# Cross attention over 64 batches: sixteen slots for x and ctx in place of ten, loads ten batches ahead in place of seven

### Which function is being tuned?

```python
scores = jnp.einsum('brd,bfd->brf', H_real, H_fake)   # H_real = x (64, 512, 512)
weights = jax.nn.softmax(scores, axis=-1)             # H_fake = ctx_1024 (64, 77, 512)
context = jnp.einsum('brf,bfd->brd', weights, H_fake)
return H_real + context
```

### What does the change do?

Two constants change. UNROLL, the number of slots and of unrolled steps, goes from 10 to 16; AHEAD, how many batches a load runs ahead of the scores, goes from 7 to 10. Sixteen batches are thus loaded ahead of the first step instead of ten, and in step t the loads of batch t+10 wait for the store of batch t-6, where those of batch t+7 waited for the store of batch t-3. The steps peeled off go from 3 to 15, and the loop runs three times over 16 steps instead of six times over 10 (for SyncE twice and five times).

```diff
-UNROLL = 10
+UNROLL = 16
 Q = 32
 H = 64
-AHEAD = UNROLL - 3
+AHEAD = UNROLL - 6
```

### What did one profiled run look like?

The page is one execution under the profiler, slowest core; times in us unless marked ns, Lnnn a source line. Parts: engine busy times, 40 slices in busy tenths (PEclk is TensorE's granted clock), DMA queues, the critical chain, the costliest instruction groups (busy, mean ns, idle before and its releaser), DMA issues.

```text
span 382.1 us, 14042 instructions
## 1 busy us (share of the span) xinstructions
PE 343.5 (90%) x5132; PEld 294.9 (77%) x5132; DVE 336.5 (88%) x583; ACT 230.0 (60%) x769; POOL 134.1 (35%) x390
## 2 busy tenths in 40 slices
PE   8799999999999999999999999999999999999963
PEld 6687887778778788788788787877878878878842
DVE  1499999999999999999999999999999999999993
ACT  1666666665665756756666666566575665666650
POOL 1423433433432442442343343343244244234320
PEclk9999999999999999999999999999999999999995
DMA  7999899999999999999999999999999999999998
GB/s 239 418 413 409 285 422 399 407 382 360 388 383 366 364 359 378 383 372 415 395 403 389 376 401 394 405 405 392 404 385 384 349 342 352 400 364 376 404 410 257
DMA packets 32031, 144.52 MB, mean 378 GB/s; under 512 B 3216, under 2 KB 15504, under 8 KB 16016
## 3 DMA queue, kind: packets, MB, share of 16 engines
q1 hardware_dynamic: 32016, 144.32, 99.3%
HBM read 77.20 MB, written 67.11 MB: 378 GB/s over the span
## 4 chain that ended last, share of the span: by engine, by line
issue 65%; POOL 24%; PE 3%; DVE 2%; DMA 2%; POOLq 1%; SPq 1%; ACT 0%; DVEq 0%
POOL probs L219 12%; POOL ctx_cols L202 6%; POOL ctx_cols L204 4%; POOL ctx_cols L203 3%; DMA x_sb<-xT 2%; PE context L294 2%; DVE pT L379 1%; DVE x_sb L374 1%; PE scores L261 1%; PE pT_ps L281 1%; POOLq L209 1%; ACT pT L317 0%; SPq L159 0%; SPq L153 0%; DVE inv_sum L413 0%
## 5 line engine op out<-in xcount | busy, mean ns | idle before, releaser
L374 DVE TENSOR_TENSOR x_sb<-context,x_sb 128x512 f32<-128x512 f32 x256 | 170.6, 688 | 5.1 <-PE context L294 1.1
L219 POOL TENSOR_TENSOR probs<-exps,inv_sum 128x308 f32<-128x308 f32 (+2 forms) x192 | 82.8, 460 | 231.3 <-DVE inv_sum L413 231.3
L317 ACT ACTIVATE pT<-pT_ps 128x512 fp32r<-128x512 f32 (+1 forms) x128 | 76.2, 595 | 133.5 <-DVE pT L379 90.1
L261 PE MATMUL scores<-ctxT_sb,x_sb 128*64 128x77 f32 x4096 | 152.3, 231 | 1.4 <-DMA x_sb<-xT 1.4
L261 PEld LDWEIGHTS scores<-ctxT_sb,x_sb 128*64 128x64 f32 x4096 | 142.3, 136 | 12.8 <-issue 12.8
L294 PE MATMUL context<-pT,ctx 128*128 128x512 f32 x512 | 135.4, 407 | 3.7 <-DVE x_sb L374 3.7
L294 PEld LDWEIGHTS context<-pT,ctx 128*128 128x128 f32 x512 | 92.3, 191 | 21.1 <-issue 4.1
L379 DVE TENSOR_TENSOR pT<-pT_ps,pT 64x512 fp32r<-64x512 f32 (+1 forms) x128 | 88.5, 691 | 4.8 <-ACT pT L317 0.7
L345 ACT ACTIVATE exps<-scores,neg_max 128x77 f32<-128x77 f32 x256 | 79.7, 325 | 7.8 <-DVE neg_max L405 7.8
L317 ACT ACTIVATE ctx<-ctx_ps 128x512 fp32r<-128x512 f32 (+1 forms) x128 | 74.9, 585 | 0.8
L281 PE MATMUL pT_ps<-identity,probs 128*128 128x128 f32 x256 | 41.9, 286 | 26.6 <-POOL probs L219 26.6
(11 more groups left out here) (12 smaller groups left out, 7.8 us busy)
## 6 DMA issues: line engine op xcount, KB each, us to landing
x_sb<-xT SPq DMA_DIRECT2D x63, 1024.0 KB, 8.7
outT<-x_sb SPq DMA_DIRECT2D x62, 1024.0 KB, 10.4
ctxT_sb<-ctxT SPq DMA_DIRECT2D x64, 154.0 KB, 6.4
outT<-x_sb SPq DMA_DIRECT2D x8, 256.0 KB, 4.0
x_sb<-xT SPq DMA_DIRECT2D x4, 256.0 KB, 4.9
```

The lines of the kernel that those rows point to most:

```text
L219: last = nc.gpsimd.tensor_tensor(probs[b.parity][:, :, cols], source, scale.to_broadcast(list(source.shape)), ALU.mult)
L261: last = nc.tensor.matmul(tiles(scores[b.parity])[h, t, :], x_sb[b.slot][:, t, c, h], ctxT_sb[b.slot][:, c, :], start=(c == 0), stop=(c == ...
L317: return nc.scalar.activation(out, in_, ACT.Copy)
L374: nc.vector.tensor_tensor(x, context[c][:].rearrange("p (t r) -> p t r", t=T), x, ALU.add).then_inc(chunk_added, 1)
```

### What were the times without the change?

| what | value |
|---|---|
| time, median of 3 runs | 386.31 us (384.01 to 390.78) |
| profiled execution, its own time | 383.9 us |
| its span in the profile | 382.1 us |
| busy: TensorE matmul / weight load | 343.5 us (90%) / 294.9 us (77%) |
| busy: VectorE / ScalarE / GpSimd | 336.5 us (88%) / 230.0 us (60%) / 134.1 us (35%) |
| DMA | 144.52 MB, mean 378 GB/s |
| granted TensorE clock, mean | 0.987 of full |

### What happened to the run time?

The kernel now needs 5.0% more time.

| what | before | after |
|---|---|---|
| time, median | 385.16 us (4 runs) | 403.84 us (403.27 to 404.94, 4 runs) |
| ratio, with its 95% interval | | 1.050 (1.045 to 1.056) |
| span of the profiled execution | 382.1 us | 401.5 us |
| mean granted TensorE clock | 0.987 | 0.968 |

The forecast was 384.3 us with a range up to 389.0; the kernel became 5% slower.

What follows compares the result with a forecast made beforehand. Compute was taken to set the pace, 5.66 us a batch, with DMA nearly full but not stalling it. Last addition 377.4 plus store about 4 gave 382 us; the median, 386.3 less 2, gave 384.3 us, range 381.5 to 389.0.

Steps and rivals of the forecast that it cites:

- the reading of the turn of the loop: In the loop before, the chain advances one batch each 5.66 us and crosses the turn without a break.
- removes no byte and no compute: The change leaves traffic and work alone; it puts six more loads ahead of the first store and loosens loads' waits on stores.
- the strongest way to slower: At the kernel's end, deeper backlog holds stores; the last lands in 18.6 us instead of 4, about 397 us; slower chance 0.06.
- The guess that late loads make the long executions of before: Timed runs of the kernel before reach 390.8 us; these were taken for executions in which slipped loads stalled compute.
- The 2 us that the forecast took off the median: More margin for late loads should bring the median of timed runs from 386.3 us down by 2 us.

### Why was the prediction wrong?

**The main cause: the loop's body grew from 10 to 16 steps, and TensorE's instructions had to be fetched again at each jump back.** The change was meant for the slots, but one constant sets both the number of slots and the number of steps written out in the loop. With TensorE's steps written out and nothing else of the change touched, the time fell from 403.8 to 389.7 us; with VectorE's written out as well, to 384.1 us, level with the kernel before (ratio 1.0005, interval 0.997 to 1.004). The other way about, the kernel before with TensorE's loop alone made 20 steps long, ten slots and all, took 403.3 us; in its longest execution the two jumps were 12.5 of 23.3 us, and another 7.0 us were later steps that waited for late loads, with a store and the load behind it on the chain that ended last.

**That it is fetching** is read from the queues of kind "instruction", q8 and q14. Once the kernel before had gone through its loop's first pass, they were all but silent: from 85 us to the end q8 moved 1 packet, in the kernel after 38. The counts fit. Written out without a loop, TensorE's 64 steps took 41 packets in q8, 0.64 a step. Before, its code was three peeled steps, a body of ten and one behind the loop, 14 steps or 9 packets, and the page showed 9: each was fetched once, and the body used six times. After, the code was 32 steps, about 20 packets, but the page showed 47. That is as much as 64 steps fetched anew and six packets more, which were not traced. The Trainium skill, in "Runtime: NRT & Kernel Launch", section "Instruction fetch mechanics", gives TensorE room for 2048 instructions, refilled in blocks of 256, and says that a taken branch whose target isn't in the current window of two such pages forces a fetch before execution goes on. The traces agree with the room of 2048: ten steps hold 10 x 160 = 1600 matmuls and weight loads and cost nothing at the turn; 14, 16 and 20 steps hold 2240, 2560 and 3200, and each stalled at every jump. They do not agree with a window of two pages, 512 instructions, on TensorE: 1600 were reused without a fetch, and the measurement decides. For the other engines the same section gives 512. VectorE stood 3.67 us at the jump of a body of 16 steps with 9 operations each, 144 in all; the waits and register instructions that the profile leaves out would have to be over two and a half times as many to bring it to 512. How many there are no run shows.

**The step that failed** was the reading of the turn of the loop. The forecast saw that the chain crossed the turn without a break, said that the change "removes no byte and no compute", and gave the turn of a longer loop no term in its sum and no place among its ways to slower. The evidence held for a body of ten steps alone. The sum should have had a term of jumps times the stall: the two jumps cost 9.0 and 10.3 us. To them come twelve more peeled steps of 5.75 us in place of 5.66, 1.1 us. Together 20.4 us, against 401.5 - 382.1 = 19.4 us between the spans; the 1 us less is at the start and end and was not taken apart.

**The size of a stall** is a wait and a slower stretch behind it. At the first jump TensorE's weight load stood 4.6 us, and 25 score matmuls later TensorE stood 2.5 us more; the granted clock from 183 to 196 us was 0.74, while it was 1.00 ahead of that and after. Around the second jump, from 283 to 297 us, it was 0.63. A level of 1.00 is 2.4 GHz; the transposes and scores in the hole took up to 1.7 times as long as usual (the longest score matmul 390 ns, against a median of 230 ns).

**The side named as the strongest way to slower did not happen.** It was that stores held up by a deeper queue would land 18.6 us after their issue at the end. The last chunk stores landed in 3.3 us (median) instead of 4.0: with the loads ten ahead, the last ones are issued at 333.6 us, and the last six slices of the span carry 170 to 251 GB/s.

**What held.** The steps of the loop outside the jumps stayed at 5.66 us, so no transfer paced them. The longer lead freed the queue: SyncE's waits for a store's landing fell from 221.3 to 9.7 us. The guess that late loads make the long executions of before is borne out as far as spread goes, though no long execution of that kernel was profiled: with ten slots the runs lay between 382.1 and 397.0 us in one set of 13, with sixteen slots and no jumps on TensorE and VectorE between 383.1 and 385.1 us in 10 runs on the same chip. The 2 us that the forecast took off the median for it did not come: the ratio with sixteen slots and no such jumps was 1.0005.

### What carries over to other kernels?

An unroll constant is also a code size. Before enlarging it, compare for each engine the instruction packets on the page with those that its code needs once: if the loop has been free because its body was still held, a body too long costs a stall at every jump back, here 5.5 to 10.3 us on TensorE (free at 10 steps, stalled at 14) and 3.4 us on VectorE (free at 10 steps, stalled at 16), and fewer jumps of a longer body are then better than more (16 steps with two jumps took 403.8 us, 14 with three 408.7 us). A clean turn of the loop in a trace speaks for the body's present length only; if more slots are wanted, write the hot engine's steps out or take the slot index apart from the unroll.

### What did the runs show of the hardware that was not expected?

- A DMA busy share of 1.00 was not the limit of the traffic. In the kernel before, with the loads held behind each store, the share was 1.00 to 1.01 at 365 to 396 GB/s between 200 and 340 us; with sixteen slots it was 1.02 at 416 to 419 GB/s. Windows of the change with TensorE's and VectorE's steps written out:

```profile
16.00:84.00 68.00, 61.76 (x932) 53.20 (x929) 61.57 (x105) 41.64 (x144) 25.03 (x72) 1.00 1.02 416
100.00:180.00 80.00, 74.18 (x1130) 63.99 (x1129) 73.80 (x128) 50.62 (x171) 29.20 (x84) 1.00 1.02 419
```

- Code written out in sequence was fetched without a visible stall on TensorE, although the data queue moved 416 to 419 GB/s beside it; only the jump showed. In this kernel, over 10,240 matmuls and weight loads, TensorE never stood longer than 0.7 us ahead of its score weight loads for no releaser; in the kernel before it was 1.6 us.
- Stalls of one engine hide those of another: VectorE's 3.4 us a jump came to light only when TensorE's were gone.
- The fifteen peeled steps take 5.75 us each and those in the loop 5.66 us, also with TensorE's and VectorE's steps written out throughout, so this is not their code. The delay lies at GpSimd. In that kernel, counted from GpSimd's first copy of a step, VectorE's reciprocal starts at 4.16 us in a peeled step (at 40.24 us) and in one of the loop (at 142.91 us) alike, but GpSimd's normalisation, which waits for it, starts at 4.51 us in the one and 4.41 us in the other. Why is open.
